# Packing the third and fourth diagonal block of an attention kernel into one slot each

## The chip, the cores and the metric

The kernel runs on the 8 NeuronCores of one Trainium2 chip. Each core has a matrix engine (TensorE, PE in the profile), a vector engine (VectorE, DVE), an engine for functions (ScalarE, ACT), a general one (GpSimd, POOL) and a queue engine that starts transfers (SyncE, SP). They run their own instruction lists and wait for each other on semaphores. The batch has four sequences. Every core computes the attention of one sequence, and the two cores that share a sequence then compute one half of its output rows each. Nothing passes between the cores, so the work of all eight is the same in kind and size. The metric is the time of the slowest core in microseconds (us).

## What is computed

A layer of a transformer on x of shape (4, 2048, 256), in float32:

```python
x = x + layernorm(attention(layernorm(x), qkv_w, proj_w, proj_b, curvature))
x = x + layernorm(experts(layernorm(x), ...))      # soft mixture of 16 experts, 16 slots each
```

Attention has 16 heads of 16 dimensions and is causal, with rotary positions. Heads 0 to 5 are ordinary softmax attention, 10 to 15 the same on rows of unit length, and heads 6 to 9 are hyperbolic:

```python
tq = sqrt(1.0 / curv + sum(q * q)); tk = sqrt(1.0 / curv + sum(k * k))
arg = maximum(-curv * (q @ k.T - tq * tk.T), 1.0 + 1e-07)
dis = sqrt(1.0 / curv) * arccosh(arg)
scores = 1.0 / (eps + dis) + causal_bias
out = softmax(scores) @ v
```

The hyperbolic heads need a square, a root, a sum, two logarithms, an inverse (by an exponential), a subtraction and an exponential for each score. The other heads need one exponential for each score.

## The kernel before, in words

There are three stages: projection of the rows (0 to about 112 us in the profiled execution), attention (to about 762 us), experts (to the end). The change touches only attention.

**Tiles.** The 16 heads form four groups of four: `STD_G`, `MIX_G`, `COS_G` (plain, one exponential for each score) and `HYP_G` (hyperbolic). A tile is a group and 512 queries (`QT`), of which there are four. A block (a unit) is 128 keys against the tile's 512 queries, for all four heads. Keys stand on the partitions, so a score buffer holds [128 keys, heads, queries]. The tile `qt` has `4 * (qt + 1)` blocks. In the last four, on the diagonal, only queries from `first_query` on are needed: 512, 384, 256 and 128 a head for the first to the fourth. There the mask is added by a second small matmul (L1244).

**Slots.** The plain groups have 120 blocks (`PLAIN`), each cut in two slots of two heads, so 240 slots (`NSLOT`). In slot s ScalarE turns the scores of two heads into probabilities (`exp_plain`, L1407). The score buffers are two pairs of PSUM banks: `score[0]` for heads 0 and 1, `score[1]` for 2 and 3. TensorE computes the scores of slot s + 1 (`scores`, L1241) at the start of its slot s, as soon as the exponential of slot s - 1 has read the buffer. Then comes the first half of the slot's side tasks, then, in every second slot, the products with the values of the block just finished (`values`, L1264), then the other side tasks. The probabilities `E` are double buffered by block, so a block's first exponential waits for the values of two blocks earlier (`pv_done`).

**Hyperbolic work** goes in 20 pairs of blocks. `STEPS_AT` lists a pair's nine ScalarE steps at places from 0 (root) to 15 (values1), a pair begins every 12 places (`PERIOD`), and `hyp_passes` spreads all the places evenly over slots `HYP_FIRST` to `HYP_LAST`. A step follows the plain exponential of its slot on ScalarE. GpSimd does for each pair, in this order: the sums of the root (`add_root`, L1544), the squares of the next pair (L1538), and the subtractions of the row maximum (L1554, with a mask at L1559 on the diagonal). Each is cut into two heads, so four instructions a pair. The logarithm of the distance (L1438) waits for the sums, the next pair's sums come behind the previous pair's subtractions, and these wait for the inverse (L1454, L1457).

**Side tasks** go through two PSUM banks (`sbank`) in turn: chunks that look for the row maximum (VectorE L1823), `take` of hyperbolic scores (L1835), and others. `side_plan` places them in the slots by costs and due times.

**Front steps.** In the last third of the slots the rows of the first 12 row blocks already get their output projection, residual and norms, in six duos. `FRONT_START` gives each duo's first slot, `FRONT_AT` the steps' offsets. On GpSimd these are `residual` (L1644, L1659), `rows` (L1644, L1663, L1664) and `squares` (L1668 to L1670); on ScalarE the small L1482 to L1504; on VectorE statistics (L1754 to L1772) and logits (L1796 to L1811). GpSimd takes a front step when its list reaches a pair's step whose slot is as late (`side_until`).

## Time and profile before

| What | Value |
|---|---|
| median of 3 runs | 826.83 us (824.78 to 827.46) |
| profiled execution | 821.37 us |
| its span, slowest core | 819.6 us |
| spans of the 8 cores | 813.2 to 819.6 us |
| mean granted TensorE clock, slowest core | 0.881 |
| ScalarE busy | 686.5 us, 811 instructions |
| GpSimd busy | 630.2 us, 531 instructions |
| exponentials of plain scores (L1407) | 240, 210.4 us |

The span is from the first to the last instruction of the slowest core; the execution around it is 1.8 us longer. Busy time is the sum over an engine's instructions. An instruction's duration on ScalarE overlaps with the next one's a little, which the start times show. A wait is the idle time of an engine ahead of an instruction, with the instruction that released it. All timeline rows count from the start of the span.

### The profile page before, as it was taken

What the parts mean: (1) busy time and instruction counts of PE and PEld (TensorE: products, weight loads), DVE (VectorE), ACT (ScalarE), POOL (GpSimd) and SP (SyncE); (2) the same over time, 40 slices, a digit from 0 to 9 for tenths busy, and PEclk for the clock granted to TensorE, in tenths of its full rate; (3) what the DMA queues carried; (4) which work ended last, traced back from release to release, by engine and by line L of the source; (5) the groups of instructions that cost most, each with busy time, mean ns of one, the idle gap of its engine ahead of it and who ended that gap; (6) DMA issues with size and microseconds to landing.
All of it is one profiled execution on the core that took longest, in us unless ns stands there. A gap on an engine that the chain in (4) does not pass through costs nothing. (4 is left out here: it accounts for less than half of the span.)

```text
span 819.6 us, 10684 instructions; the slowest of 8 cores (813.2 to 819.6 us)
## 1 busy us (share of the span) xinstructions
PE 641.2 (78%) x3680; PEld 265.8 (32%) x3680; DVE 514.2 (63%) x1032; ACT 686.5 (84%) x811; POOL 630.2 (77%) x531
## 2 busy tenths in 40 slices
PE   4878485788878897877888987887877756777985
PEld 2455451222222232222223222232322322223874
DVE  2888763677567675676676666666656643323884
ACT  3567658989999998999999999898898889887453
POOL 3567625678867788987867897889999899596785
PEclk9989677999799999799798999779788988779998
DMA  4003777991000002000000001100000000000701
GB/s 122 26 1 103 144 194 135 194 158 59 1 21 1 21 1 73 22 0 22 1 0 1 1 1 52 36 22 2 14 13 1 14 14 1 13 1 1 141 2 51
DMA packets 35683, 34.41 MB, mean 42 GB/s; under 512 B 7662, under 2 KB 34862, under 8 KB 35118
## 3 DMA queue, kind: packets, MB, share of 16 engines
q1 hardware_dynamic: 35630, 33.74, 17.8%
q8 instruction: 29, 0.48, 0.2%
q14 instruction: 24, 0.20, 0.1%
HBM read 25.96 MB, written 7.77 MB: 41 GB/s over the span
## 5 line engine op out<-in xcount | busy, mean ns | idle before, releaser
L1823 DVE TENSOR_REDUCE k_mxp<-b_side 128x1 f32<-128x512 f32 (+3 forms) x384 | 221.4, 611 | 123.9 <-PE b_side L1281 85.3
L1407 ACT ACTIVATE b_E<-b_score 128x1024 f32<-128x1024 f32 (+1 forms) x240 | 210.4, 892 | 22.5 <-PE b_score L1244 11.1
L1241 PE MATMUL b_score<-k_QS,k_KS 102*128 102x512 bf16 (+1 forms) x480 | 152.8, 391 | 71.8 <-ACT b_E L1407 62.6
L1538 POOL TENSOR_TENSOR b_EH<-b_A 128x1024 f32<-128x1024 f32 (+3 forms) x80 | 130.1, 1636 | 90.0 <-DVE b_A L1835 89.8
L1281 PE MATMUL b_side<-k_KS,k_QS 102*128 102x512 bf16 (+3 forms) x384 | 143.8, 396 | 48.0 <-DVE k_mxp L1823 30.3
L1554 POOL TENSOR_TENSOR b_A<-b_A,b_M 128x1024 f32<-128x1024 f32 (+3 forms) x80 | 161.1, 2028 | 23.3 <-ACT b_A L1457 12.3
L1544 POOL TENSOR_TENSOR b_A<-b_A,b_EH 128x1024 f32<-128x1024 f32 (+3 forms) x80 | 160.3, 2033 | 2.3 <-ACT b_EH L1431 2.3
L1264 PE MATMUL b_out<-b_E,k_V 128*17 128x512 f32 (+1 forms) x960 | 131.1, 621 | 0.5 <-ACT b_E L1407 0.5
L1835 DVE TENSOR_SCALAR b_A<-b_side 128x512 f32<-128x512 f32 (+1 forms) x160 | 95.5, 632 | 33.3 <-PE b_side L1293 32.2
L1281 PEld LDWEIGHTS b_side<-k_KS,k_QS 102*128 102x128 bf16 x384 | 37.8, 101 | 177.4 <-DVE k_mxp L1823 111.7
L1241 PEld LDWEIGHTS b_score<-k_QS,k_KS 102*128 102x128 bf16 x480 | 42.8, 104 | 161.6 <-ACT b_E L1407 111.3
L1444 ACT ACTIVATE b_A<-b_A,k_eps_dis,k_root 128x1024 f32<-128x1024 f32 (+1 forms) x80 | 87.8, 1151 | 0.0
L1438 ACT ACTIVATE b_A<-b_A 128x1024 f32<-128x1024 f32 (+3 forms) x80 | 71.0, 929 | 8.7 <-POOL b_A L1544 8.6
L1462 ACT ACTIVATE b_A<-b_A 128x2048 f32<-128x2048 f32 (+3 forms) x40 | 65.9, 1653 | 5.7 <-POOL b_A L1559 3.5
L1293 PE MATMUL b_side<-k_QS,k_KS 102*128 102x512 bf16 (+1 forms) x160 | 55.7, 379 | 8.7 <-DVE k_mxp L1823 2.3
L1431 ACT ACTIVATE b_EH<-b_EH,k_m_one 128x2048 f32<-128x2048 f32 (+1 forms) x32 | 60.6, 1941 | 0.2
L1457 ACT ACTIVATE b_A<-b_A 128x4096 f32<-128x4096 f32 x12 | 43.4, 3614 | 0.0
L1244 PE MATMUL b_score<-k_neg_upb,k_identb 128*128 128x128 bf16 x192 | 42.6, 240 | 0.0
L569 POOL TENSOR_TENSOR k_Y<-k_KS 128x256 f32<-128x256 f32 x16 | 17.9, 1117 | 26.4 <-DVE k_KS L656 26.4
L932 PE MATMUL a_qk<-i_w,a_xT 128*128 128x512 f32 x64 | 34.0, 657 | 5.2 <-ACT a_xT L793 5.0
L1264 PE MATMUL b_out<-b_A,k_V 128*17 128x512 f32 (+3 forms) x320 | 37.4, 542 | 0.7 <-ACT b_A L1462 0.7
L1293 PEld LDWEIGHTS b_side<-k_QS,k_KS 102*128 102x128 bf16 x160 | 15.7, 100 | 50.0 <-DVE b_A L1835 14.5
(307 smaller groups left out, 977.8 us busy)
## 6 DMA issues: line engine op xcount, KB each, us to landing
parts<-k_KS SPq DMA_DIRECT2D x8, 768.0 KB
k_QS<-parts SPq DMA_DIRECT2D x72, 64.0 KB
b_M<-m_dram SPq DMA_DIRECT2D x4, 1024.0 KB, 4.9
k_KS<-parts SPq DMA_DIRECT2D x8, 384.0 KB
i_X<-x SPq DMA_DIRECT2D x4, 512.0 KB, 5.1
k_KS<-parts SPq DMA_DIRECT2D x8, 256.0 KB
c_w<-w SPq DMA_DIRECT2D x4, 512.0 KB, 6.3
k_QS<-parts SPq DMA_DIRECT2D x12, 128.0 KB
```

Of the source, the lines that this page charges most:

```text
L1241: ins = t.matmul(score[half][:, x, c0:QT], keys(g, h, kb * P, P), stack[0:KROWS, h, c0:QT], start=True, stop=not masked)
L1264: ins = t.matmul(obank[hyp][32 * h:32 * h + PW, c0:QT], V[:, g, kb, PW * h:PW * h + PW], probs[:, h, c0:QT], start=(kb == 0), stop=(kb == ...
L1281: ins = t.matmul(out[:, 0:wide], queries(g, qt)[0:KROWS, h, j * P:(j + 1) * P], keys(g, h, c * QT, wide), start=True, stop=not diag)
L1293: ins = t.matmul(out[:, c0:QT], keys(HYP_G, h, kb * P, P), queries(HYP_G, qt)[0:KROWS, h, c0:QT], start=True, stop=True)
L1407: a.activation(E[:, n % 2, 2 * half:2 * half + 2, c0:QT], score[half][:, :, c0:QT], ACT.Exp).then_inc(e_ready, 1)
L1438: a.activation(x, x, ACT.Ln).then_inc(ln2_done, 1)
L1444: ins = a.activation(x, x, ACT.Ln, bias=k["eps_dis"][:, :], scale=k["root"][:, h:h + 1])
L1538: g_.tensor_tensor(hyp_tile(EH, n, half), x, x, ALU.mult).then_inc(sq_done, 1)
L1544: g_.tensor_tensor(x, x, hyp_tile(EH, n, half), ALU.add).then_inc(sum_pool, 1)
L1554: ins = g_.tensor_tensor(x, x, M[:, hh, c0:QT], ALU.subtract)
L1823: v.tensor_reduce(mxp[:, j * G + h, c:c + 1], src[:, 0:wide], AX_X, ALU.min if g == HYP_G else ALU.max).then_inc(side_free, 1)
L1835: v.tensor_scalar(A[:, u // 2 % 2, u % 2, h, c0:QT], src[:, c0:QT], ARG_MIN, None, ALU.max).then_inc(side_free, 1)
```

## The change

The third and fourth block of each diagonal take one slot each instead of two: all four heads are scored into one score buffer, and one exponential reads them. Four heads of 256 columns just fill the two banks of a buffer, and four heads of 128 half of it. The buffers now alternate by slot instead of by half. There are 216 slots instead of 240, and the numbers that place other work by slot are given anew: a hyperbolic pair begins every 10 places (`HYP_FIRST` 5), front steps start at other slots, `KEYS_FROM` is 14, side tasks for a pair start five slots ahead of its root instead of six. Waits that used slot numbers use `plain_end` or the index of the block.

```diff
-NSLOT = 2 * NP
-HYP_FIRST, HYP_LAST = 6, NSLOT - 1
+def packed(qt, kb):
+    return kb - JB * qt >= 2
+
+PLAIN_SLOTS = [(n, half) for n, (g, qt, kb) in enumerate(PLAIN) for half in range(1 if packed(qt, kb) else 2)]
+NSLOT = len(PLAIN_SLOTS)
+HYP_FIRST, HYP_LAST = 5, NSLOT - 1
...
-PERIOD = 12
-STEPS_AT = {"root": 0, "dist0": 5, "dist1": 6, "log0": 7, "log1": 8, "inverse0": 9, "inverse1": 10, "values0": 14,
-            "values1": 15}
+PERIOD = 10
+STEPS_AT = {"root": 0, "dist0": 4, "dist1": 5, "log0": 6, "log1": 7, "inverse0": 8, "inverse1": 9, "values0": 12,
+            "values1": 13}
...
-FRONT_START = (172, 180, 188, 196, 213, 221)
+FRONT_START = (155, 162, 170, 177, 192, 199)
...
+def plain_end(g, qt, kb=None):
+    kb = JB * (qt + 1) - 1 if kb is None else kb
+    return plain_slot(g, qt, kb) + (1 if packed(qt, kb) else 2)
...
-            s = where["root", n // 2] - 6 + n % 2 * 2 + h // 2
+            s = where["root", n // 2] - 5 + n % 2 * 2 + h // 2
...
+        def scores_at(s):
+            n, half = PLAIN_SLOTS[s]
+            _, qt, kb = PLAIN[n]
+            c0 = first_query(qt, kb)
+            if packed(qt, kb):
+                return score[s % 2][:, :, :].rearrange("p a (b c) -> p (a b) c", b=2)[:, :, 0:QT - c0]
+            return score[s % 2][:, :, c0:QT]
...
-                    for x in range(2):
+                    out = scores_at(s)
+                    for x in range(G if packed(qt, kb) else 2):
                         h = 2 * half + x
-                        ins = t.matmul(score[half][:, x, c0:QT], keys(g, h, kb * P, P), stack[0:KROWS, h, c0:QT],
+                        ins = t.matmul(out[:, x, :], keys(g, h, kb * P, P), stack[0:KROWS, h, c0:QT],
...
-                        pe.wait_ge(e_ready, 2 * n + 2 + TWO)
+                        pe.wait_ge(e_ready, plain_end(*PLAIN[n]) + TWO)
...
-                    if s and s % 2 == 0 and s <= NSLOT:
-                        values(s // 2 - 1, False)
+                    if s and s <= NSLOT and s == plain_end(*PLAIN[PLAIN_SLOTS[s - 1][0]]):
+                        values(PLAIN_SLOTS[s - 1][0], False)
...
                 def exp_plain(s):
-                    n, half = s // 2, s % 2
+                    n, half = PLAIN_SLOTS[s]
+                    heads = slice(0, G) if packed(*PLAIN[n][1:]) else slice(2 * half, 2 * half + 2)
                     c0 = first_query(*PLAIN[n][1:])
                     if half == 0:
                         act.wait_ge(pv_done, n - 2 + 1 + TWO)
                     act.wait_ge(s_ready, s + 1)
-                    a.activation(E[:, n % 2, 2 * half:2 * half + 2, c0:QT], score[half][:, :, c0:QT],
+                    a.activation(E[:, n % 2, heads, c0:QT], scores_at(s),
                                  ACT.Exp).then_inc(e_ready, 1)
```

In the changed program lines from 1407 on are 25 higher, those of the score and values matmuls 24.

**ScalarE, third and fourth block of the last `COS_G` tile.** The names: `b_E<-b_score` is a plain exponential, `b_A<-b_A` at L1462 (L1487 after) the hyperbolic values, at L1438 (L1463) a distance logarithm, `b_hw` the small chain for the row maximum. Before:

```order
L1407 ACTIVATE b_E<-b_score 128x2x256
L1462 ACTIVATE b_A<-b_A 128x4x256
L1407 ACTIVATE b_E<-b_score 128x2x256
L1462 ACTIVATE b_A<-b_A 128x4x128
L1407 ACTIVATE b_E<-b_score 128x2x128
L1396 ACTIVATE b_hw<-b_hw,k_eps_dis 128x16
L1399 ACTIVATE k_mhyp<-b_hw 128x4x4
L1407 ACTIVATE b_E<-b_score 128x2x128
L1438 ACTIVATE b_A<-b_A 128x1024 x2
```

and now (the two of 384 columns are the second block, which before stood ahead of the root):

```order
L1432 ACTIVATE b_E<-b_score 128x2x384 x2
L1487 ACTIVATE b_A<-b_A 128x4x256
L1432 ACTIVATE b_E<-b_score 128x4x256
L1487 ACTIVATE b_A<-b_A 128x4x128
L1420 ACTIVATE b_hw<-b_hw,k_eps_dis 128x16
L1423 ACTIVATE k_mhyp<-b_hw 128x4x4
L1432 ACTIVATE b_E<-b_score 128x4x128
L1463 ACTIVATE b_A<-b_A 128x1024 x2
```

Four exponentials have become two, and the pair's root comes one block earlier relative to the plain blocks.

**TensorE at the same blocks.** `b_score` are scores and their mask, `b_side` a side task, `b_out` the values. Before, from the values of the second block on:

```order
L1264 MATMUL b_out<-b_E,k_V 17x384 x4
L1281 MATMUL b_side<-k_KS,k_QS 128x512
L1241 MATMUL b_score<-k_QS,k_KS 128x128
L1244 MATMUL b_score<-k_neg_upb,k_identb 128x128
L1241 MATMUL b_score<-k_QS,k_KS 128x128
L1244 MATMUL b_score<-k_neg_upb,k_identb 128x128
L1281 MATMUL b_side<-k_KS,k_QS 128x512 x2
L1241 MATMUL b_score<-k_QS,k_KS 128x128
L1244 MATMUL b_score<-k_neg_upb,k_identb 128x128
L1241 MATMUL b_score<-k_QS,k_KS 128x128
L1244 MATMUL b_score<-k_neg_upb,k_identb 128x128
L1264 MATMUL b_out<-b_E,k_V 17x256 x4
```

and now:

```order
L1268 MATMUL b_score<-k_neg_upb,k_identb 128x128
L1305 MATMUL b_side<-k_KS,k_QS 128x512 x2
L1265 MATMUL b_score<-k_QS,k_KS 128x128
L1268 MATMUL b_score<-k_neg_upb,k_identb 128x128
L1265 MATMUL b_score<-k_QS,k_KS 128x128
L1268 MATMUL b_score<-k_neg_upb,k_identb 128x128
L1265 MATMUL b_score<-k_QS,k_KS 128x128
L1268 MATMUL b_score<-k_neg_upb,k_identb 128x128
L1265 MATMUL b_score<-k_QS,k_KS 128x128
L1268 MATMUL b_score<-k_neg_upb,k_identb 128x128
L1305 MATMUL b_side<-k_KS,k_QS 128x512
L1288 MATMUL b_out<-b_E,k_V 17x384 x4
```

The eight score and mask matmuls of the fourth block stand in one row, ahead of the second block's values (17x384).

**GpSimd at the end of the stage.** L1554 (L1579 after) are subtractions, L1559 (L1584) their masks, L1668 to L1670 (L1693 to L1695) the squares of the last duo. Before:

```order
L1554 TENSOR_TENSOR b_A<-b_A,b_M 128x2x256
L1559 TENSOR_TENSOR b_A<-b_A,k_neg_upb 128x2x128
L1554 TENSOR_TENSOR b_A<-b_A,b_M 128x2x256
L1559 TENSOR_TENSOR b_A<-b_A,k_neg_upb 128x2x128
L1668 TENSOR_TENSOR k_QS<-k_QS 128x2
L1669 TENSOR_TENSOR k_QS<-k_QS 128x2
L1670 TENSOR_SCALAR k_QS<-k_QS 128x2
L1554 TENSOR_TENSOR b_A<-b_A,b_M 128x2x128
L1559 TENSOR_TENSOR b_A<-b_A,k_neg_upb 128x2x128
L1554 TENSOR_TENSOR b_A<-b_A,b_M 128x2x128
L1559 TENSOR_TENSOR b_A<-b_A,k_neg_upb 128x2x128
```

and now:

```order
L1579 TENSOR_TENSOR b_A<-b_A,b_M 128x2x256
L1584 TENSOR_TENSOR b_A<-b_A,k_neg_upb 128x2x128
L1579 TENSOR_TENSOR b_A<-b_A,b_M 128x2x256
L1584 TENSOR_TENSOR b_A<-b_A,k_neg_upb 128x2x128
L1579 TENSOR_TENSOR b_A<-b_A,b_M 128x2x128
L1584 TENSOR_TENSOR b_A<-b_A,k_neg_upb 128x2x128
L1579 TENSOR_TENSOR b_A<-b_A,b_M 128x2x128
L1584 TENSOR_TENSOR b_A<-b_A,k_neg_upb 128x2x128
L1693 TENSOR_TENSOR k_QS<-k_QS 128x2
L1694 TENSOR_TENSOR k_QS<-k_QS 128x2
L1695 TENSOR_SCALAR k_QS<-k_QS 128x2
```

The squares of the last duo have moved behind the last subtraction.

## Rows read from the trace of the kernel before

**Rows 1.** The page: busy us (share of the span) x instructions, by engine.

```profile
PE 641.2 (78%) x3680; PEld 265.8 (32%) x3680; DVE 514.2 (63%) x1032; ACT 686.5 (84%) x811; POOL 630.2 (77%) x531
```

**Rows 2.** Windows A:B (us), length, busy us (instructions) by engine, clock, DMA share, GB/s.

```profile
124.00:550.00 426.00, 347.17 (x2014) 107.03 (x2015) 282.30 (x512) 404.98 (x400) 335.03 (x245) 0.89 0.18 39
550.00:706.00 156.00, 118.20 (x644) 46.92 (x646) 84.02 (x183) 138.24 (x145) 146.34 (x102) 0.87 0.03 8
706.00:758.00 52.00, 39.18 (x219) 15.21 (x211) 15.34 (x45) 43.95 (x62) 36.96 (x43) 0.80 0.02 6
```

**Rows 3.** ScalarE's waits, 112 to 762: us in total, times, longest.

```profile
ACT b_E L1407 <- PE b_score L1244: 11.1, 17, 1.4
ACT b_E L1407 <- PE b_score L1241: 10.6, 15, 1.1
ACT k_QS L1486 <- DVE k_QS L1772: 9.1, 4, 2.9
ACT b_A L1438 <- POOL b_A L1544: 8.6, 11, 1.3
ACT k_QS L1482 <- POOL k_QS L1670: 4.1, 2, 2.7
```

**Rows 4.** Timeline of ScalarE: start us, us, instruction, [idle before].

```profile
304.54 0.58 ACT L1407 ACTIVATE b_E<-b_score 128x512 f32<-128x512 f32 x1
305.01 1.05 ACT L1462 ACTIVATE b_A<-b_A 128x1024 f32<-128x1024 f32 x1
...
306.96 0.38 ACT L1407 ACTIVATE b_E<-b_score 128x256 f32<-128x256 f32 x1
307.22 0.32 ACT L1396 ACTIVATE b_hw<-b_hw,k_eps_dis 128x16 f32<-128x16 f32 x1
...
315.20 1.01 ACT L1407 ACTIVATE b_E<-b_score 128x1024 f32<-128x1024 f32 x1
316.10 2.36 ACT L1444 ACTIVATE b_A<-b_A,k_eps_dis,k_root 128x1024 f32<-128x1024 f32 x2
```

**Rows 5.** Timeline of ScalarE, third and fourth block of the first tile.

```profile
120.76 0.60 ACT L1407 ACTIVATE b_E<-b_score 128x512 f32<-128x512 f32 x1 [1.40 <-PE b_score L1244]
121.88 0.60 ACT L1407 ACTIVATE b_E<-b_score 128x512 f32<-128x512 f32 x1 [0.52 <-PE b_score L1244]
123.05 0.38 ACT L1407 ACTIVATE b_E<-b_score 128x256 f32<-128x256 f32 x1 [0.57 <-PE b_score L1244]
```

**Rows 6.** Timeline of ScalarE and GpSimd around the root at 361 us.

```profile
353.55 3.61 ACT L1457 ACTIVATE b_A<-b_A 128x4096 f32<-128x4096 f32 x1
...
357.24 9.29 POOL L1554 TENSOR_TENSOR b_A<-b_A,b_M 128x1024 f32<-128x1024 f32 x4 [1.12 <-ACT b_A L1457]
...
366.50 9.33 POOL L1544 TENSOR_TENSOR b_A<-b_A,b_EH 128x1024 f32<-128x1024 f32 x4
...
371.73 2.02 ACT L1438 ACTIVATE b_A<-b_A 128x1024 f32<-128x1024 f32 x2
...
375.86 1.06 ACT L1438 ACTIVATE b_A<-b_A 128x1024 f32<-128x1024 f32 x1 [0.89 <-POOL b_A L1544]
```

**Rows 7.** Timeline of ScalarE, GpSimd and VectorE, last 20 us of the stage.

```profile
740.58 0.20 ACT L1482 ACTIVATE k_QS<-k_QS 128x2 f32<-128x2 f32 x1 [2.65 <-POOL k_QS L1670]
...
753.54 0.19 POOL L1668 TENSOR_TENSOR k_QS<-k_QS 128x2 f32<-128x2 f32 x1
...
754.36 0.20 ACT L1482 ACTIVATE k_QS<-k_QS 128x2 f32<-128x2 f32 x1 [1.49 <-POOL k_QS L1670]
...
756.10 0.88 DVE L1796 TENSOR_SCALAR k_KS<-b_side,k_QS 128x256 f32<-128x256 f32 x2 [3.51 <-PE b_side L1341]
...
757.34 0.63 ACT L1462 ACTIVATE b_A<-b_A 128x512 f32<-128x512 f32 x1 [0.87 <-POOL b_A L1559]
...
757.99 0.69 DVE L1811 TENSOR_REDUCE k_neg_max<-k_KS 128x2 f32<-128x512 f32 x1
...
761.00 0.42 DVE L1857 TENSOR_TENSOR k_Y<-b_side,b_RZ 128x256 f32<-128x256 f32 x1
```

35 lines of the change are left out of this document (17 added, 18 removed).

## The prediction

> **What bounds the kernel now.** I read the page first, then the windows, ScalarE's list of waits, and last the timelines. The page shows ScalarE as the busiest engine, 686.5 us of an 819.6 us span [rows 1]. The change touches only the attention stage, which in this trace lasts from about 112 to 762 us. The windows cut that stage in three. From 124 to 550 ScalarE works 405.0 of 426 us, 95%, and GpSimd 335.0. From 550 to 706 GpSimd works 146.3 of 156 us, 94%, and ScalarE 138.2: here GpSimd sets the pace, as the front steps (residual, rows) lie beside the hyperbolic pairs on it. From 706 to 758 ScalarE has 44.0 of 52 us and GpSimd 37.0, so waits decide [rows 2]. TensorE and VectorE are below 82% in all three. So the question is what the change does to ScalarE's work and to its waits. The waits [rows 3] are: 21.7 us for scores (11.1 for a masked block, 10.6 for a plain one), 9.1 and 4.1 us for the small front steps, 8.6 us for GpSimd's sums ahead of the distance logarithms. The chain of waits of the page begins after the stage and tells nothing of it.
>
> **What is removed on ScalarE.** There are 12 tiles of plain heads, each with a third block (256 columns a head) and a fourth (128). Before, each block is two exponentials of two heads; now one of four. So 12 times two of 512 columns become one of 1024, and 12 times two of 256 become one of 512. What counts is not the duration but the step to the next start, since they overlap: 512 columns started at 304.54 and the next at 305.01, so 0.47; 256 columns 306.96 to 307.22, 0.26; 1024 columns 315.20 to 316.10, 0.90 [rows 4]. The gain is 12 x (0.94 - 0.90) + 12 x (0.52 - 0.47) = 0.5 + 0.6 = 1.1 us. Without overlap it would be 12 x (1.16 - 1.01) + 12 x (0.76 - 0.58) = 4.0 us. I take 1.1, since in these rows the engine had work queued, as it has through most of the stage.
>
> The Trainium skill (ScalarE: Activation LUTs, What ACT_TABLE_LOAD costs) puts a fixed 186 ns on an activation and lets back-to-back ones overlap by 93, so that each of the 24 dropped would save 93 ns, 2.2 us in all. The rows here give 45 ns each, about half. By that rule the sum below would be 1.1 us lower; I keep to the rows.
>
> No matmul, no VectorE or GpSimd instruction and no DMA is removed or added. The rest is waits.
>
> **Waits for scores.** 11.1 us in 17 waits end on a masked score matmul [rows 3]. The first tile, before any hyperbolic work, has 2.5 us of them in blocks three and four alone: 1.40, 0.52, 0.57 [rows 5]. TensorE scores two heads, ScalarE takes 0.6 us for them and waits again. With four heads in one slot ScalarE has 0.90 and then 0.47 us of work at a time and two handovers fewer; the first (1.40) stays, as the scores of four heads come no sooner than those of two. I take 0.8 us off here. The other masked waits hold at most 11.1 - 2.5 = 8.6 us, part of it on blocks one and two, which stay as they are. The orders of TensorE show what is against it: the products for the second block now stand in the slot just before the fourth block's exponential, and this exponential waits for them, since the buffer of the probabilities is reused two blocks later. Formerly there was a slot more between. Behind the exponential on ScalarE stand the hyperbolic steps of the slot and everything after. ScalarE's list holds no wait for such a product today [rows 3]. Its ends: nothing, or what one handover costs when TensorE is late, 0.5 to 1.4 us [rows 5], in each of 12 tiles, so 6 to 17 us; most slots hold a hyperbolic step of 1 to 3.6 us behind the exponential, under which TensorE's two side products and four values fit, so I stay near the lower end and price it at 0.8 us over all tiles. Gain on the others, a quarter of 8.6, is 2.2. Net for this part: -0.8 - 2.2 + 0.8 = -2.2 us, between -8 and +9.
>
> **Waits for GpSimd.** A pair now comes every 10 places of 1.03 slots instead of 12 of 0.96. Between the end of a pair's inverse and the fourth distance logarithm of the next pair GpSimd must do four subtractions (9.3) and four sums (9.3): from 357.16 to 375.83, 18.7 us, and there ScalarE waited 0.89 [rows 6]. ScalarE's work in that gap was 375.86 - 0.89 - 357.16 = 17.8 us, of which the exponentials were three of 1024 columns, one of 768 (about 0.7), and two each of 512 and 256: 2.7 + 0.7 + 0.94 + 0.52 = 4.9, so the hyperbolic steps are 12.9. With the change the order puts two of 1024, two of 768, the packed 1024 and 512, and one more of 1024 there: 1.8 + 1.4 + 0.9 + 0.47 + 0.9 = 5.5, together 18.4, and the wait shrinks to 0.3. In a stretch without a diagonal the gap held about 9 full exponentials (8.1, together 21.0) and will hold 7 (6.3, together 19.2): the slack over GpSimd's 18.7 falls from 2.3 to 0.5 us, but stays above zero. So waits at diagonals become shorter and the plain gaps lose their margin. There are 12 pairs with a 4096-column inverse, thus 12 such gaps. Ends: all 8.6 us of today's waits go, or each of the 12 plain gaps waits what the margin lost, 1.8 - 0.5 = 1.3 us more, +16. I take 0. Between 550 and 706 GpSimd has the same work and sets the pace, so there no ScalarE gain counts, which is why I shorten the score gain above to a quarter.
>
> **The end of the stage.** Before, the lengths of duo 4 were late on GpSimd and ScalarE waited 2.65 us; those of duo 5 cost it 1.49 [rows 7]. Now the small squares of duo 4 stand right behind the last sums and the residual of duo 5, well ahead of the slot that needs them, so most of the 2.65 goes; half of it turns up as waits elsewhere (the last pair's subtractions stand behind the same rows step), so -1.3. The squares of duo 5 move behind the very last subtractions, which start earlier by what the squares took: 753.54 to 754.36, 0.8 us. But the logits of duo 5 then come after the last subtraction: the squares again (0.8), three small steps of ScalarE (between nothing and the 1.7 us from 754.36 to 756.10, where the wait ended on TensorE's product; I take 0.7), VectorE's logits from 756.10 to 758.68 (2.6), and the two last tiles that are transposed back (half of the 2.7 us from 758.68 to 761.42, the other half being the copies out of PSUM, which now stand ahead of the logits: 1.4). That is 5.5 us after the last subtraction, where it was 757.34 to 761.42, 4.1 us. Net 5.5 - 4.1 - 0.8 = +0.6, rounded down to +0.5 as the copies overlap. Together -0.8, between -4 and +3.
>
> **The sum.** -1.1 - 2.2 + 0 - 0.8 = -4.1 us. The profiled execution took 821.37 us around its span of 819.6, so the changed kernel would profile at 817.3. The median of the runs is 826.83, 5.5 above the profiled one; the saving carries over: 826.83 - 4.1 = 822.7.
>
> **Rivals.**
> First, nothing measurable: the score waits are set by side products and by TensorE's clock (0.87 to 0.89 granted) and not by the number of handovers, and what the diagonals gain the gaps lose. For it: 10.6 us of waits end on unmasked scores, which the change doesn't touch. Only -1.1 and the tail's half gain are left, 825.5.
> Second, slower: GpSimd is late for the distances in the plain gaps. Price: 12 gaps by half the 1.3 us, +8, less the other gains of 4.1, so +4 or 831. It decides from the point where the sums end more than 0.5 us later than 18.7 us after the inverse, which one front step (1.3 to 3.7 us) or a late root brings about. Against it: today's waits of 8.6 us stand in 11 places only, with a margin everywhere else.
> Third, larger gain: the masked waits go almost wholly and so do the diagonal waits for GpSimd, -8 to -10, 818. Against it: the third of the stage paced by GpSimd.
> Fourth, the change doesn't do what it says: the last slots are no fewer in time, as the third and fourth block get the same TensorE work in half the slots and the wait for the products named above takes 1 us in each of 12 tiles: +12 less 4, +8, 835. Little speaks for it.
>
> **How the numbers follow.** 0.38 for the forecast (2.5 to 6.5 us gained), 0.25 for no change, 0.18 for the second rival, 0.12 for the third, 0.07 for the fourth. About 0.3%, 2.5 us, is what a measurement can tell from no change. Faster: 0.38 + 0.12 = 0.50; same 0.25; slower 0.25. The likeliest case's own range is 820 to 824.5; the range that holds 8 in 10 reaches 816 to 832.
>
> **What would show it.** ScalarE has 24 exponentials fewer and its work in the stage is 1 us less. The masked score waits fall from 11.1 to near 9. Waits of the distances for the sums stay near 8.6 but move from diagonals to plain stretches; if they rise above 12 the second rival holds. In the last 20 us the 2.65 us wait is gone and the logits end the stage. The fourth block's exponential waiting for a values product, in more than a few tiles, would prove the fourth rival; a GpSimd share below 90% in the front steps' stretch would show that the pace there was not GpSimd's.

## The result and the profile after

The changed kernel is slower. Its median is 828.58 us (825.52 to 843.82, 12 runs) against 825.40 us for the kernel before on the same chip, a ratio of 1.0049 with a 95% interval of 1.0026 to 1.0071. The forecast was 822.7 us, 4.1 faster, with half of the chance on faster. The profiled execution has a span of 826.3 us on its slowest core, core 2, where before it was 819.6 on core 6. Two of its eight cores (2 and 3) also took 64.1 and 62.1 us for the experts where the others took 57.5 to 59.4, at a granted clock of 0.76 and 0.79 against 0.92 to 0.94; executions in which a whole half of the chip is like that are left out of the ratios and means in this text. The experts' program is not changed, so the comparison below is of the attention stage. There the granted clock of TensorE, mean of the eight cores, is 0.871, and 0.877 before.

The page and the windows of core 2, as in [rows 1, 2]:

```profile
PE 648.5 (78%) x3680; PEld 272.8 (33%) x3680; DVE 513.0 (62%) x1032; ACT 684.8 (83%) x787; POOL 630.3 (76%) x531
...
L1432 ACT ACTIVATE b_E<-b_score 128x1024 f32<-128x1024 f32 (+1 forms) x216 | 206.2, 970 | 22.6 <-PE b_out L1288 15.1
...
124.00:550.00 426.00, 349.79 (x2020) 107.20 (x2021) 281.30 (x509) 397.12 (x379) 331.34 (x239) 0.88 0.18 38
550.00:706.00 156.00, 119.30 (x627) 47.63 (x626) 82.94 (x180) 139.11 (x141) 143.29 (x101) 0.83 0.03 8
706.00:758.00 52.00, 38.85 (x252) 15.54 (x251) 17.03 (x47) 43.80 (x61) 40.55 (x46) 0.90 0.02 6
```

ScalarE has its 24 instructions fewer (787 for 811) and 1.7 us less work. But in the first window it worked 397 of 426 us where it was 405: 8 us more idle time in the stretch that holds most of the packed blocks. The page's group for the plain exponentials, L1432 (L1407 before), names the main cause in its last column: 15.1 us of idle time that a values product (L1288) ended. ScalarE's waits, to be set beside [rows 3]:

```profile
ACT b_E L1432 <- PE b_out L1288: 15.1, 9, 6.0
ACT b_A L1463 <- POOL b_A L1569: 13.5, 19, 1.3
ACT k_QS L1511 <- DVE k_QS L1797: 9.0, 6, 2.6
ACT b_A L1487 <- POOL b_A L1584: 5.3, 4, 3.4
ACT b_E L1432 <- PE b_score L1268: 4.6, 6, 1.5
ACT b_E L1432 <- PE b_score L1265: 2.7, 7, 0.5
```

Score waits (L1265, L1268) fell from 21.7 to 7.3 us. A wait for values that had not been there takes 15.1. Waits for GpSimd's sums (L1569) rose from 8.6 to 13.5, in 19 places instead of 11.

Single cores differ by some us, so from here on each kernel is read as the mean of the eight cores of its profiled execution. "Exponentials" is the time from the start of the first plain exponential to the start of the last; "tail" runs from there to the first transfer of the experts stage. "Masks" is ScalarE's wait for GpSimd's subtractions ahead of the last hyperbolic exponential.

| Kernel | exponentials | tail | sum | score waits | values waits | sums | masks | ratio, 95% interval |
|---|---|---|---|---|---|---|---|---|
| before | 640.9 | 6.2 | 647.1 | 21.4 | 0 | 10.5 | 5.9 | 1 |
| after | 642.6 | 8.3 | 651.0 | 8.3 | 12.7 | 14.7 | 7.1 | 1.0049, 1.0026 to 1.0071 |

So 3.9 us are to be explained (one profiled execution of each kernel; the ratio of the timed runs, 1.0049, is 4.0 us): 1.8 in the exponentials, where 3.3 less had been forecast, and 2.1 in the tail, where 0.8 less had been forecast.

**Where the longest wait stands.** Of the 15.1 us for values, 6.0 are one wait. This is the timeline of core 2 around it (start, duration, instruction, idle time before it and what ended it; SPq is SyncE's queue, issuing transfers):

```profile
146.31 11.65 SPq L419 DMA_DIRECT2D k_QS<-parts  x27
158.00 4.32 SPq L408 DMA_DIRECT2D k_KS<-parts  x6
161.29 0.60 ACT L1432 ACTIVATE b_E<-b_score 128x512 f32<-128x512 f32 x1 [0.57 <-PE b_out L1288]
161.78 1.14 ACT L1463 ACTIVATE b_A<-b_A 128x512 f32<-128x512 f32 x2
162.37 3.84 SPq L419 DMA_DIRECT2D k_QS<-parts  x9
167.28 0.58 PE L1305 MATMUL b_side<-k_KS,k_QS 102*128 102x512 bf16 x1 [5.25 <-DMA k_QS<-parts]
168.92 1.02 ACT L1432 ACTIVATE b_E<-b_score 128x1024 f32<-128x1024 f32 x1 [6.00 <-PE b_out L1288]
```

ScalarE's list alone says "TensorE's values product was late". The line of TensorE says why: a side product (a chunk, L1305) stood ahead of it and waited 5.25 us for queries whose load had not landed. The order list of the planner has this chunk, the first of the third hyperbolic tile, in slot 19 of 216; before, it stood in slot 25 of 240. The kernel before, around the same load (core 6):

```profile
150.12 15.93 SPq L405 DMA_DIRECT2D k_QS<-parts  x36
164.99 0.38 ACT L1407 ACTIVATE b_E<-b_score 128x256 f32<-128x256 f32 x1 [1.26 <-PE b_score L1244]
168.60 1.02 ACT L1407 ACTIVATE b_E<-b_score 128x1024 f32<-128x1024 f32 x1 [1.08 <-PE b_score L1241]
```

The nine transfers that this product waits for are the last nine of the 27, issued from 154.1 to 158.0 us; by the semaphore that counts them the last one lands at 167.1. (The nine issued from 162.4 on are those of another tile.) In the kernel before they are the third nine of the 36, issued from 158.3 to 162.2, and the last one lands at 167.3. So the load ends at about the same time whatever the slots do: at 167.2 us before and 168.7 after, on the mean of eight cores. The chunk starts at 169.2 before, 2.0 us behind the landing, and no core waits there for its load. After, its turn comes some 5 us earlier, and TensorE waits: 5.0 to 5.5 us in seven cores and 2.2 in one. In a stretch of 20 us around it, ScalarE's plain exponentials waited 1.6 us before and 6.7 after, on the mean of eight cores. While TensorE waits, hardly any engine of core 2 works, and the transfers are dense (in the window row the share of the 16 transfer engines is the number before the last; it passes 1 where transfers overlap on an engine):

```profile
162.00:166.00 4.00, 0.04 (x1) 0.00 (x0) 0.52 (x2) 0.92 (x2) 1.46 (x4) 1.00 1.15 170
```

Lined up by block instead of by slot (start of the block's first exponential, mean of eight cores), the loss shows as one step: the last block of the second plain tile starts at 162.8 us before, 162.9 after; the next block at 166.3 and 170.4.

**An earlier load stands in both kernels.** The second longest wait for values, 4.97 us, also has a load behind it. TensorE cannot score the second plain tile before its queries are there, and they land at 126.8 us on core 2:

```profile
126.91 1.01 PE L1265 MATMUL b_score<-k_QS,k_KS 102*128 102x512 bf16 x2 [9.65 <-issue]
128.97 1.02 ACT L1432 ACTIVATE b_E<-b_score 128x1024 f32<-128x1024 f32 x1 [4.97 <-PE b_out L1288]
```

The kernel before has the same wait of TensorE (5.6 to 9.1 us; after, 7.0 to 10.1). ScalarE waits 1.7 us for it before and 3.8 after, on the mean of eight cores, and starts this tile at 129.9 us before and 131.0 after: what packing saves in the first tile only lengthens the wait for this load.

### The profile page after: what moved, and what is told of

It reads as the page before. It is cut to its first block and busy times, and to the rows that moved or that the text cites. A ratio compares the mean times of both kernels' runs of the same rounds, so it can differ in the third digit from the quotient of the medians.

```text
span 826.3 us, 10656 instructions; the slowest of 8 cores (818.9 to 826.3 us)
## 1 busy us (share of the span) xinstructions
PE 648.5 (78%) x3680; PEld 272.8 (33%) x3680; DVE 513.0 (62%) x1032; ACT 684.8 (83%) x787; POOL 630.3 (76%) x531
## 5 line engine op out<-in xcount | busy, mean ns | idle before, releaser
L1432 ACT ACTIVATE b_E<-b_score 128x1024 f32<-128x1024 f32 (+1 forms) x216 | 206.2, 970 | 22.6 <-PE b_out L1288 15.1
L1265 PE MATMUL b_score<-k_QS,k_KS 102*128 102x512 bf16 (+1 forms) x480 | 148.7, 387 | 72.4 <-ACT b_E L1432 59.7
L1305 PE MATMUL b_side<-k_KS,k_QS 102*128 102x512 bf16 (+3 forms) x384 | 144.6, 404 | 52.2 <-DVE k_mxp L1848 28.6
L1579 POOL TENSOR_TENSOR b_A<-b_A,b_M 128x1024 f32<-128x1024 f32 (+3 forms) x80 | 161.2, 2029 | 13.7 <-ACT b_A L1479 6.9
L1569 POOL TENSOR_TENSOR b_A<-b_A,b_EH 128x1024 f32<-128x1024 f32 (+3 forms) x80 | 160.5, 2034 | 1.7 <-ACT b_EH L1456 1.7
L1288 PE MATMUL b_out<-b_E,k_V 128*17 128x512 f32 (+1 forms) x960 | 132.4, 629 | 0.0
L1305 PEld LDWEIGHTS b_side<-k_KS,k_QS 102*128 102x128 bf16 x384 | 38.0, 102 | 183.1 <-DVE k_mxp L1848 114.1
L1265 PEld LDWEIGHTS b_score<-k_QS,k_KS 102*128 102x128 bf16 x480 | 42.5, 104 | 160.9 <-ACT b_E L1432 103.8
L1463 ACT ACTIVATE b_A<-b_A 128x1024 f32<-128x1024 f32 (+3 forms) x80 | 71.8, 929 | 13.7 <-POOL b_A L1569 13.5
L1487 ACT ACTIVATE b_A<-b_A 128x2048 f32<-128x2048 f32 (+3 forms) x40 | 66.3, 1657 | 7.5 <-POOL b_A L1584 5.3
L1317 PE MATMUL b_side<-k_QS,k_KS 102*128 102x512 bf16 (+1 forms) x160 | 53.8, 372 | 8.5 <-DVE k_KS L1828 2.5
L1268 PE MATMUL b_score<-k_neg_upb,k_identb 128*128 128x128 bf16 x192 | 40.3, 236 | 0.0
L1288 PE MATMUL b_out<-b_A,k_V 128*17 128x512 f32 (+3 forms) x320 | 38.2, 550 | 0.1
```

The lines of the kernel that those rows point to most:

```text
L1265: ins = t.matmul(out[:, x, :], keys(g, h, kb * P, P), stack[0:KROWS, h, c0:QT], start=True, stop=not masked)
L1288: ins = t.matmul(obank[hyp][32 * h:32 * h + PW, c0:QT], V[:, g, kb, PW * h:PW * h + PW], probs[:, h, c0:QT], start=(kb == 0), stop=(kb == ...
L1305: ins = t.matmul(out[:, 0:wide], queries(g, qt)[0:KROWS, h, j * P:(j + 1) * P], keys(g, h, c * QT, wide), start=True, stop=not diag)
L1317: ins = t.matmul(out[:, c0:QT], keys(HYP_G, h, kb * P, P), queries(HYP_G, qt)[0:KROWS, h, c0:QT], start=True, stop=True)
L1432: a.activation(E[:, n % 2, heads, c0:QT], scores_at(s), ACT.Exp).then_inc(e_ready, 1)
L1463: a.activation(x, x, ACT.Ln).then_inc(ln2_done, 1)
```

## The experiments

My first theory had four parts: the early chunk costs 5 us; the tail costs 2 us, as the front's last steps come late; the values product costs some us in the packed slots; and GpSimd is late for the sums (the second rival of the prediction). The first four runs undid the first three, one at a time and together.

**One part undone at a time.**

```diff
# e1_chunk: the first chunk of the third hyperbolic tile no earlier than slot 23 (the planner then has it in 25)
-  tiles.append((due, g, q_at[qt, g] + LOAD_SLOTS if qt ...
+  tiles.append((due, g, max(q_at[qt, g] + LOAD_SLOTS, 23 * ((g, qt) == (HYP_G, 2))) if qt ...
# e2_tail: the last two duos of the front two slots sooner
-FRONT_START = (155, 162, 170, 177, 192, 199)
+FRONT_START = (155, 162, 170, 177, 190, 197)
# e3_values: in packed slots the values product ahead of all side products
+  if s < NSLOT and packed(*PLAIN[PLAIN_SLOTS[s][0]][1:]):
+      some = 0
# e4_all: the three together
```

> The changed kernel with one edit: the first row-maximum chunks of hyperbolic query tile 2 may start at slot 23 instead of 14, so they move from slot 19 to slot 25. Theory A (the planner counts slots, the query load takes microseconds): in the changed kernel TensorE stood 5.2 us at 162 to 167 us for these queries and ScalarE 6.0 us behind it. With the edit that wait is gone, ScalarE's waits released by value products fall from about 15 to 9 us, and the kernel is 4 to 6 us faster than the changed one, level with the one before. Rival B (the load's delay was slack that other waits take up): the wait goes but others grow by as much, and the time stays within 1.5 us of the changed kernel.

> The changed kernel with the last two duos of front steps two slots earlier (190 and 197 instead of 192 and 199), so the last logits stand at slot 216, ahead of the copies of the last tiles, and the last small squares ahead of the last subtraction, as in the kernel before. Theory A: the stage's end after the last plain exponential, 8.3 us in the changed kernel against 6.2 before, returns to about 6.2, and the kernel is 2 us faster than the changed one. Rival B: the front steps now meet the last pairs on GpSimd two slots earlier and hold up their subtractions, so the gain at the end is paid by waits ahead of it and the time does not move by more than 1 us.

> The changed kernel with one edit on TensorE: in the slots of the packed blocks the value products come right behind the scores, ahead of the side tasks. Theory A (the packed exponentials wait for the products of two blocks earlier because side tasks stand ahead of them): the seven small waits of 0.3 to 0.9 us on value products, 4.1 us together, go, and the kernel is 2 to 4 us faster than the changed one; the two long ones of 5.0 and 6.0 us stay, as a load causes them. Rival B: side tasks come later instead and VectorE and GpSimd hand back the gain, so the time is within 1 us.

> The three edits together (chunks of hyperbolic tile 2 from slot 23, last two duos two slots earlier, value products first in packed slots). If the three waits are separate, the gains add: 5 + 2 + 3 = 10 us faster than the changed kernel, about 6 us faster than the one before (819 against 825). If waits for GpSimd take over, half of that at most, and the list of ScalarE's waits shows more than 14 us for the sums.

| Kernel | exponentials | tail | sum | score waits | values waits | sums | masks | ratio, 95% interval |
|---|---|---|---|---|---|---|---|---|
| e1_chunk | 637.1 | 8.3 | 645.4 | 9.2 | 7.6 | 13.1 | 6.7 | 1.0018, 0.9994 to 1.0043 |
| e2_tail | 645.6 | 8.9 | 654.5 | 7.4 | 13.4 | 13.5 | 11.3 | 1.0097, 1.0070 to 1.0124 |
| e3_values | 642.9 | 8.3 | 651.2 | 13.7 | 6.8 | 13.8 | 6.6 | 1.0052, 1.0039 to 1.0065 |
| e4_all | 639.9 | 8.4 | 648.3 | 9.7 | 6.4 | 12.7 | 11.5 | 1.0081, 1.0049 to 1.0112 |

The chunk part held: 5.5 us less in the exponentials, no wait of TensorE for these queries on any core, values waits down by 5.1. Of the 7.6 us of values waits that are left, 3.9 are the wait for the earlier load. The exponentials were then 3.8 us shorter than in the kernel before. The time shows less of it: the ratio fell by 0.003 (2.6 us) and not by 0.0067. The profiled execution of e1_chunk was a lucky one: the mean span of its eight cores is 815.4 us, where eleven of its runs have 817.7 on the mean and sixteen runs of the kernel before have 818.0. Over the runs a core of e1_chunk is thus only 0.3 us shorter than before, and its slowest core 1.5 us longer, as its cores differ more from each other (817.7 to 823.8 from mean to slowest, against 818.0 to 822.3). The cost of the load is clearer in the next pair of runs, e8_logits and e10_two.

The tail part fell. Bringing both duos forward laid their steps on GpSimd against the last pairs: masks 11.3 us for 7.1, and the tail no shorter.

The values part fell as well. Placed first, the product is waited for 5.9 us less and the scores 5.4 us more: TensorE has the same work ahead of ScalarE's next step in either order. Part of it is the load again, which this edit leaves in place and which now shows under another name (core 2 of e3_values):

```profile
ACT b_E L1434 <- PE b_score L1265: 7.8, 4, 5.3
ACT b_E L1434 <- PE b_out L1288: 7.7, 5, 3.8
```

The longest wait is 5.3 us for a score product, where it was 6.0 for a values product. e4_all did not add up: the profiled execution is 1.2 us above before in attention, the timed runs 6.7 us. Over the runs the mean core is 2.6 us longer than before and the slowest core 5.9, so most of the difference is again that the cores differ more; why they do, no run shows.

**The suspected cost put into the kernel that lacks it, and the tail again.**

```diff
# e9_early: the kernel before, the same chunk in slot 20 instead of 25
+  first = ("chunk", HYP_G, 2, 0, 0, 0)
+  flow[next(s for s in flow if first in flow[s])].remove(first)
+  flow[20].append(first)
# e8_logits: the changed kernel, logits of duo 5 in slot 216 instead of 218
-  return FRONT_START[duo] + FRONT_AT[what]
+  return FRONT_START[duo] + FRONT_AT[what] - 2 * ((duo, what) == (FRONT_DUOS - 1, "logits"))
# e10_two: e1_chunk and e8_logits together
# e11_three: e10_two with the old table of places, 216 slots
-PERIOD = 10   (distances 4, 5; inverse 8, 9; values 12, 13)
+PERIOD = 12   (distances 5, 6; inverse 9, 10; values 14, 15)
```

> The kernel before, with one side product moved: the first chunk of the third hyperbolic tile stands in slot 20 instead of slot 25, which is where the changed kernel has it in time. It is the suspected cost put into the kernel that lacks it. Theory (this product waits for the load of its queries, which lands at about 167 us whatever the slot, and TensorE stands in order behind it): TensorE shows a wait of 4 to 6 us for k_QS at about 162 to 167 us, ScalarE's next exponential waits as long, the first-to-last exponential time grows from 640.9 by 3.5 to 5.5 us, ratio 1.004 to 1.007. Rival (the wait is hidden, as TensorE has slack there and catches up within the next hyperbolic steps): the wait is there on TensorE, but the stage grows by less than 1 us, ratio below 1.002.

> The changed kernel, with one step moved: the logits of the last duo of the front stand in slot 216 instead of 218, so TensorE's product for them stands ahead of the last values products and of the filler matmuls of slot 218. Theory (the logits are late because their product stands behind the fillers): the product is done before ScalarE's lengths end, VectorE's logits start about 2 us sooner, and the stage ends 7 us after the last exponential instead of 8.3; the time falls by about 1 us, to a ratio of 1.003 to 1.004 against the kernel before. Rival (the tail is set by the last pair's chain of subtractions, inverse and values, and VectorE's copies only change places with the logits): tail 8 to 8.5 us, no change. Waits inside the stage stay as they are in both.

> The changed kernel with the two edits together: the first chunk of the third hyperbolic tile no earlier than slot 23, and the last duo's logits in slot 216. Theory (these two are what the change costs; the rest of it is a gain): exponentials 637 us from first to last, tail 7 us, attention 644.3 against 647.1 of the kernel before, ratio 0.996 to 0.998. Rival (the waits for GpSimd's sums, 13 to 15 us against 10.5, are the cost and stay): ratio 1.000 to 1.002.

> As the previous kernel, and with the hyperbolic steps' old table of places (a pair every 12 places, distances at 5 and 6, inverse at 9 and 10, values at 14 and 15) laid over the 216 slots, so that 7 of 12 places lie between a pair's inverse and the next pair's last distance, and not 5 of 10: 58% of a pair's time as in the kernel before, against 50%. Theory (the new table took GpSimd's room for subtractions and sums): ScalarE's waits for the sums fall from 13 to 15 us to about 10.5, those for the masks' subtractions may rise by 1 to 2, and it is 1 to 3 us faster than the previous kernel, ratio 0.993 to 0.996. Rival (GpSimd's work in a pair's time is what it is, and a wait for sums that goes comes back as a wait for subtractions): both sums together stay, no difference from the previous kernel beyond 1 us.

| Kernel | exponentials | tail | sum | score waits | values waits | sums | masks | ratio, 95% interval |
|---|---|---|---|---|---|---|---|---|
| e9_early | 647.3 | 5.8 | 653.1 | 27.3 | 0 | 10.5 | 5.5 | 1.0109, 1.0053 to 1.0165 |
| e8_logits | 642.6 | 9.0 | 651.5 | 9.4 | 12.3 | 13.8 | 7.6 | 1.0044, 1.0017 to 1.0072 |
| e10_two | 637.5 | 9.0 | 646.5 | 8.6 | 7.6 | 14.1 | 7.0 | 0.9980, 0.9947 to 1.0014 |
| e11_three | 647.9 | 7.7 | 655.7 | 14.9 | 8.5 | 9.5 | 14.7 | 1.0123, 1.0075 to 1.0172 |

e9_early settles the load. One product, moved five slots forward in a kernel without packing, lengthens the exponentials by 6.4 us. The waits of TensorE and the timeline of core 0 show it (6.8 of the 8.2 us are this product, the rest is another one at 131 us):

```profile
PE b_side L1284 <- DMA k_QS<-parts: 8.2, 2, 6.8
...
162.42 0.58 ACT L1410 ACTIVATE b_E<-b_score 128x512 f32<-128x512 f32 x1
170.67 0.58 PE L1284 MATMUL b_side<-k_KS,k_QS 102*128 102x512 bf16 x1 [6.83 <-DMA k_QS<-parts]
171.78 0.38 ACT L1410 ACTIVATE b_E<-b_score 128x256 f32<-128x256 f32 x1 [8.78 <-PE b_score L1247]
```

At this product TensorE waits 2.3 to 6.8 us, 4.9 on the mean of eight cores, where before none waits for the load, and ScalarE's plain exponentials wait 8.8 us in that stretch against 1.6. It grew by a little more than the 3.5 to 5.5 us expected, and the ratio of 1.0109 is above the 1.004 to 1.007. The rival, that TensorE's slack hides the wait, is out.

e10_two and e8_logits, timed side by side, differ in the edit of e1_chunk alone (it holds back the chunks behind the first one too; e9_early moves just the first). Without the wait the exponentials are 5.1 us shorter, the ratio is 0.9980 and not 1.0044 (5.3 us), and the mean core is 5.9 us shorter over the runs. So the cost of the load shows in the time as well.

e8_logits moved the logits and made the tail longer, 9.0 for 8.3: the product (2 us) now stood ahead of the values products of the last blocks. The expected gain from passing the filler matmuls did not come, and so e10_two missed its tail of 7 us too.

e11_three was meant to give GpSimd its room back, and it did: sums 14.1 to 9.5 us, below the 10.5 of the kernel before. It was 9.2 us slower than e10_two all the same, where 1 to 3 us faster was expected. With 12 places a pair over 216 slots the places are 0.86 slots apart, so 17 slots hold two hyperbolic steps in a row, where the changed kernel has none and the kernel before three. The waits of core 1:

```profile
ACT b_A L1487 <- POOL b_A L1584: 10.0, 4, 5.3
ACT b_E L1432 <- PE b_out L1288: 9.8, 11, 3.9
ACT b_A L1463 <- POOL b_A L1569: 9.6, 13, 1.4
```

That last number of sums is again about what the kernel before had; the wait for the masks' subtractions, up to 5.3 us at once, took its place. The longer waits for sums were thus no net cost that this other table would give back.

**What the table does without packing; the narrow fourth block; the front's end.**

```diff
# e5_table: the kernel before (not packed, 240 slots) with the new table of places, no load waited for
-PERIOD = 12   (distances 5, 6; inverse 9, 10; values 14, 15)
+PERIOD = 10   (distances 4, 5; inverse 8, 9; values 12, 13)
+  ... max(q_at[qt, g] + LOAD_SLOTS, 25 * ((g, qt) == (HYP_G, 2)))
# e12_front: e1_chunk, and steps of the front sooner by so many slots
+SOONER = {(4, "logits"): 2, (5, "row_lengths"): 1, (5, "turn_x"): 1, (5, "squares"): 1, (5, "lengths"): 2,
+          (5, "logits"): 2}
# e13_narrow: e1_chunk, and a fourth block's probabilities in columns that the second block leaves free
-  act.wait_ge(pv_done, n - 2 + 1 + TWO)
+  act.wait_ge(pv_done, n - (4 if fourth(n) else 2) + 1 + TWO)
+  return E[:, n % 2, heads, 0:QT - c0] if fourth(n) else E[:, n % 2, heads, c0:QT]
# e14_best: e12_front and e13_narrow together
# e15_last: e14_best with lengths of duo 5 in slot 215 and its logits in 215
# e16_last2: e15_last without the narrow fourth block
```

> The kernel before, not packed, with 240 slots, with the new table of places alone (a pair every 10 places, distances at 4 and 5, inverse at 8 and 9, values at 12 and 13), and the first chunk of the third hyperbolic tile no earlier than slot 25, so that no load is waited for. Between a pair's inverse and the next pair's last distance then lie 6.8 slots on a mean and not 7.5. Theory (the table and not the packing brought the longer waits for GpSimd's sums): these waits are 14 us on a mean core against 10.5, and the waits for masks' subtractions shrink from 5.9; the time lies within 0.2% of before, as each pays for the other. Rival (the packing brought them, as ScalarE comes to the sums sooner): sums 10 to 11 us as before.

> The changed kernel, the first chunk of the third hyperbolic tile no earlier than slot 23, and the end of the front brought forward: logits of duo 4 two slots sooner (209), of duo 5 the row lengths, the turn and the squares one sooner (211, 212, 212), lengths and logits two sooner (214, 216). So the squares of duo 5 stand ahead of the last subtraction on GpSimd. Theory (the stage's end is a chain of the front steps on VectorE and TensorE: logits of duo 4, moments, turn, squares, product, logits; it did not move when ScalarE's work ended sooner): the logits of duo 5 begin 2 to 3 us sooner, the tail after the last exponential is 6 to 7 us instead of 8.3, attention 643 to 644 us, 2 us faster than with the first edit alone, ratio 0.996 to 0.999. Rival (the last pair's subtractions get a squares step ahead of them and ScalarE waits for them): exponentials longer by as much as the tail is shorter, no difference from the first edit alone (1.0018).

> The changed kernel, the first chunk of the third hyperbolic tile no earlier than slot 23, and the probabilities of each fourth block (128 columns a head) in columns 0 to 127 of their buffer, which the second block doesn't use; its exponential then waits for the values product of four blocks before and not of two. Theory (the exponential of the packed fourth block waits for a product that stands only one slot ahead): the waits of 128x512 exponentials for the values product, 0.3 to 0.9 us each, go (about 3 to 4 of the 7.6 us on a mean core), some of it comes back as waits for scores; exponentials 635 to 636.5 us instead of 637.1, ratio 0.999 to 1.001. Rival (TensorE's load in the packed slots is the limit, four score products and a mask, side products and values): the waits move to the scores and nothing is gained, 1.0018.

> The three edits together: first chunk no earlier than slot 23, the front's end brought forward, the fourth block's probabilities in columns 0 to 127. Theory (they act at different places and add up): exponentials 636 us, tail 6.5 us, ratio 0.994 to 0.997. Rival (where ScalarE comes sooner, GpSimd's chain of sums and subtractions is the limit): the sum waits grow from 13 to 15 or more and the ratio is 0.998 to 1.001.

> As the kernel with the three edits, but the logits of duo 5 in slot 215 (not 216) and its lengths in 215 (not 214): the product stands ahead of the values products of the last two blocks, and the lengths behind the exponential of slot 214. Theory (the end is the order on TensorE): the product begins at about 752 and not 754.2, the logits are done 1.5 to 2 us sooner, tail after the last exponential 6.5 to 7.5 us, attention 644.5 to 645.5, ratio 0.996 to 0.999. Rival (product and values share TensorE, so the last exponential and the copies get what the logits gain): attention 646 to 647 us as with the three edits, ratio 1.000 to 1.001.

> The same without the narrow fourth block, so its exponential waits for the values product of two blocks before. Theory: tail as in the kernel beside it, exponentials 0 to 1 us longer, ratio 0.997 to 1.000. Rival (the order at the end gives nothing): as with the first edit alone, 1.001 to 1.002.

| Kernel | exponentials | tail | sum | score waits | values waits | sums | masks | ratio, 95% interval |
|---|---|---|---|---|---|---|---|---|
| e5_table | 646.8 | 8.1 | 654.9 | 28.6 | 0 | 10.2 | 8.4 | 1.0091, 1.0073 to 1.0110 |
| e12_front | 639.9 | 9.1 | 648.9 | 10.3 | 7.2 | 12.8 | 6.6 | 1.0015, 0.9994 to 1.0036 |
| e13_narrow | 638.1 | 8.7 | 646.8 | 9.8 | 6.5 | 14.2 | 7.5 | 0.9999, 0.9980 to 1.0017 |
| e14_best | 637.8 | 8.8 | 646.5 | 8.1 | 6.5 | 14.0 | 6.9 | 1.0005, 0.9992 to 1.0018 |
| e15_last | 637.8 | 7.6 | 645.4 | 9.3 | 6.5 | 13.6 | 8.1 | 0.9980, 0.9949 to 1.0011 |
| e16_last2 | 637.1 | 7.5 | 644.6 | 7.8 | 7.4 | 13.9 | 8.1 | 0.9970, 0.9940 to 1.0000 |

e5_table: the table alone is a loss, 7.8 us in attention. It does not lengthen the waits for sums (10.2 us), so the theory fell and the rival holds: packing did. That it does so because ScalarE comes to the distances sooner is argued, not measured. Its own cost shows as waits for scores, up to 2.9 us at once (core 3):

```profile
ACT b_E L1407 <- PE b_score L1244: 14.3, 17, 2.6
ACT b_E L1407 <- PE b_score L1241: 14.2, 12, 2.9
```

With e1_chunk as the packed partner (same table, no load waited for), packing is worth 9.7 us in the exponentials (646.8 to 637.1); by the ratios, 1.0091 and 1.0018, it is some 6 us. The old table with packing costs as much as the new one without: table and slot count only work together.

e13_narrow took away what makes the fourth block's exponential wait for values: the places with such a wait went from 7 to 3.5 on a mean core. But only 1.1 of 7.6 us went, 0.6 came back as score waits, 1.1 as sums, and the exponentials were no shorter. Its four waits on core 4 hold 9.8 us:

```profile
ACT b_E L1440 <- PE b_out L1296: 9.8, 4, 4.5
```

The 4.5 us among them are the wait for the earlier load again. So the waits of 0.3 to 0.9 us at the packed exponentials were not worth removing. Of the two long ones e1_chunk removed one, and no run tried the other.

**The tail** needed its own reading. In the changed kernel (core 2):

```profile
753.58 0.19 POOL L1693 TENSOR_TENSOR k_QS<-k_QS 128x2 f32<-128x2 f32 x1
753.90 0.60 ACT L1432 ACTIVATE b_E<-b_score 128x512 f32<-128x512 f32 x1 [0.62 <-PE b_out L1288]
754.39 0.62 ACT L1487 ACTIVATE b_A<-b_A 128x512 f32<-128x512 f32 x1
755.37 0.29 ACT L1524 ACTIVATE k_QS<-k_QS,k_scale 128x2 f32<-128x2 f32 x1
756.18 1.89 PE L1365 MATMUL b_side<-k_KS,k_V 128*128 128x256 f32 x8
758.11 0.88 DVE L1821 TENSOR_SCALAR k_KS<-b_side,k_QS 128x256 f32<-128x256 f32 x2 [1.80 <-PE b_side L1365]
760.00 0.69 DVE L1836 TENSOR_REDUCE k_neg_max<-k_KS 128x2 f32<-128x512 f32 x1
761.51 0.42 DVE L1882 TENSOR_TENSOR k_Y<-b_side,b_RZ 128x256 f32<-128x256 f32 x1
```

Before, the squares (L1693, before L1668) came 3.8 us ahead of the last hyperbolic exponential (L1462) and the logits 1.2 us ahead of it [rows 7]. Here they come 0.8 us ahead and 3.7 us behind it. VectorE then waits 1.8 us for the product, not for ScalarE's lengths, which are done at 755.66. In e12_front and e14_best the steps were ordered again, but the product still stood behind the values product of the block before the last, and the tail was 9.1 and 8.8 us where 6 to 7 had been expected. In e16_last2 it stands ahead of it (core 2):

```profile
747.80 1.99 PE L1369 MATMUL b_side<-k_KS,k_V 128*128 128x256 f32 x8
747.94 0.60 ACT L1436 ACTIVATE b_E<-b_score 128x512 f32<-128x512 f32 x1
749.84 0.88 DVE L1825 TENSOR_SCALAR k_KS<-b_side,k_QS 128x256 f32<-128x256 f32 x2 [4.24 <-PE b_side L1369]
754.74 0.42 DVE L1886 TENSOR_TENSOR k_Y<-b_side,b_RZ 128x256 f32<-128x256 f32 x1
```

The product now runs beside the last exponential. From its start to the end of the stage it is 7.4 us (747.80 to 755.16), the chain of product, logits, copies, turns and normalising. In the kernel before (core 2) it is 7.4 us too, from 753.38 to 760.74. The tail is 7.5 us, on all eight cores. Of the 2.1 us that had been lost, 0.8 came back this way; 1.3 stayed. e16_last2 is 2.5 us below before in attention, and over its runs the mean core is 2.5 us shorter too (816.8 against 819.3). Its ratio, which goes by the slowest core, is 0.9970, with an interval that ends at 1.0000: a gain of the size of what can be measured, and the best of the fourteen variants tried. By that measure no kernel here is faster than before beyond doubt.

## Why the prediction was wrong

**The step that was missing: the loads.** The prediction counted matmuls, exponentials and waits, and said that no transfer is added. None is. But its sum has no term for when a load lands against when it is used. The planner places a tile's chunks by slots: not before 7 slots (`LOAD_SLOTS`) behind the slot of the load, then by due times. The first chunk of the third hyperbolic tile stood 16 slots behind its load's slot and now stands 12 behind it. The load landed at about 168 us in both kernels, and the chunk's turn came some 5 us sooner, ahead of it. It cost 5.5 us in the exponentials. Had it not been there, they would have been 3.8 us shorter (e1_chunk) where the terms for ScalarE's work, the scores and GpSimd come to 3.3. That these two agree is in part luck: the gain at the scores was twice the forecast and waits for GpSimd took part of it back, as shown below, and the 3.8 is from one lucky execution.

The slow end of the range for the score waits had a values product as the thing that goes wrong, and one does show up in ScalarE's list; its price there, 0.5 to 1.4 us in each of 12 tiles, was a price for the wrong thing. The fourth rival gave it 1 us in each tile. The trace of core 2 has it in 9 places, and the prediction's own sign ("in more than a few tiles") would call the fourth rival proved. But two of the nine, both behind loads, hold 11.0 of the 15.1 us, and where e13_narrow removed half of the places the exponentials were no shorter.

**ScalarE's own work: the size held.** The start-to-start steps forecast for a packed slot were 0.90 and 0.47 us. In the profile after (core 2):

```profile
309.98 1.02 ACT L1432 ACTIVATE b_E<-b_score 128x1024 f32<-128x1024 f32 x1 [1.17 <-PE b_score L1268]
310.90 0.62 ACT L1487 ACTIVATE b_A<-b_A 128x512 f32<-128x512 f32 x1
...
312.32 0.60 ACT L1432 ACTIVATE b_E<-b_score 128x512 f32<-128x512 f32 x1 [0.34 <-PE b_out L1288]
312.81 2.00 ACT L1463 ACTIVATE b_A<-b_A 128x1024 f32<-128x1024 f32 x2
```

These two steps are 0.92 and 0.49 us, which would make the gain 12 x (0.94 - 0.92) + 12 x (0.52 - 0.49) = 0.6 us. Single rows are too coarse for that. Over all plain exponentials of the eight cores with the next instruction right behind them, the median step is 0.264 us for 256 columns and 0.477 for 512 before, and 0.478 for 512 and 0.904 for 1024 after. That is 0.05 us for each of the 24 merged, 1.2 us, so the 1.1 us stands. By the fixed share and the overlap of an activation in the Trainium skill (ScalarE: Activation LUTs, What ACT_TABLE_LOAD costs) the estimate had been 2.2; the trace shows about half of it.

**Waits for scores: the sign right, the size and the place not.** The forecast was 11.1 falling to near 9 for masked blocks and plain ones unchanged, 2.2 us in all. On core 2 masked ones are 4.6 us and plain ones, which were to stay at 10.6, are 2.7. On the mean of eight cores both together fell from 21.4 to 8.3 us, and 12.7 came up as waits for values. In e1_chunk, free of the load, it is 21.4 against 9.2 + 7.6: 4.6 us gained, twice the 2.2.

**Waits for GpSimd: taken as unchanged, in fact 5.4 us more.** Sums rose by 4.2 us and masks by 1.2. The prediction's own mark for the second rival was more than 12 us of sums; 14.7 passed it. The picture of a plain gap losing its margin was right (19 places of 0.7 us each instead of 11), and e5_table shows that it comes with packing. But e11_three shows that it isn't what made the kernel slower: where these waits went, others took their place. With the load gone sums are still 13.1 us and the exponentials are shorter than before. So the second rival described a wait that is there and is not what made the kernel slower than before. How much shorter the exponentials would be without it, no run shows.

**GpSimd's share in the front steps' stretch** is 143.3 of 156 us, 92%, above the 90% that the prediction set as its mark.

**The end of the stage: -0.8 forecast, +2.1 measured.** The 2.65 us wait for the squares of duo 4 went, as said. The rest was worked out from VectorE and ScalarE only, with logits that start when the lengths are done. TensorE's product, 2 us, and what stands ahead of it in the order were left out; it starts 1.8 us late for VectorE. And the tail is measured from ScalarE's last exponential, which ends sooner when slots are saved, while the front's chain on GpSimd and VectorE doesn't: part of what the slots save is no gain at all here. That part is argued from the rows above and not shown by a run of its own; the runs show 0.8 us of the 2.1 to be order on TensorE.

**The account.** Table and packing without the load's wait: -3.8 us (e1_chunk). The load's wait: +5.5. The tail: +2.1. Together +3.8, measured +3.9 in attention. The three are differences of the same table, so that they add up proves nothing; what holds the second up is e9_early (+6.4 us from this product alone) and e10_two against e8_logits (5.1 us). The first is from one execution: over the runs e1_chunk is 0.3 us below before for the mean core, so the gain of packing is less certain than the cost of the load.

Not settled: 1.3 us of the tail; what the earlier load keeps back of the gain; why the cores of e1_chunk and e4_all differ more than those of the kernel before; and what part the clock has, which is 0.006 lower in attention after the change.

## What to carry to other kernels

A distance counted in slots stands for time. If a change makes slots fewer or shorter, every such distance (loads ahead of use, due times, offsets) has to be looked up in us: find in the trace when each load lands, and ask whose turn now comes before that. Packing may also shorten work that a load was hiding behind, and then it gains nothing there. TensorE takes its list in order, so one side product that waits for a load holds up scores and values, and ScalarE's list names only those. And before costing a gain on the busiest engine, follow what ends the stage: in the kernel before, the last 7.4 us are a chain that does not begin with that engine.
